# Reordered opening, whole-partition stack DMAs, masked keys on VectorE and expert sums on GpSimd in a fused attention and expert layer

### What does this kernel compute?

```python
xn = layernorm(x)                                   # x: (4, 512, 128) float32
x  = x + local_attention(xn) + ffn(xn)

# local_attention: 16 heads of 8, chunks of 16 tokens, once in place and once with dilation 3
q, k, v = heads(xn @ Wq.T + bq), heads(xn @ Wk.T + bk), heads(xn @ Wv.T + bv)
out = softmax(q k^T * SCALE) v                      # per chunk
local = linear(local_out + atrous_out, Wo, bo)

# ffn: latent causal attention over 512 tokens, then experts
y = xn + mla(rmsnorm(xn))                           # 16 heads of 8, half of each with rotary
n = rmsnorm(y)
shared   = silu(n @ Wg_s) * (n @ Wu_s) @ Wd_s
w        = normalised top 2 of 7 of sigmoid(n @ W_router + bias)
combined = sum_e w[:, e] * (silu(n @ Wg_r[e]) * (n @ Wu_r[e])) @ Wd_r[e]
ffn      = y + shared + combined
```

### What does the change do?

- The plan runs WF before the transpose XT(0, 1). For batch 0 LN writes xr directly from x, and VectorE makes xn only after the folded weights. The statistics of batch 0 come after the memsets on VectorE, and GpSimd's first root after its memsets.
- The split of the queries of batch 0 into three parts moves to VectorE. Each part is stored as soon as it is there for batch 0. The stores read every second partition, each part by a broadcast, and the order of the terms differs.
- Two DMAs of 112 rows each replace four DMAs of 48 rows in the reload of a batch's stacks. The rows between the two slots are filled once in DRAM, which has room for two batches in place of four.
- The four masked keys of GpSimd move to VectorE. GpSimd keeps the copies of k_part and q_part.
- In DOWN, ScalarE writes the weighted tiles to SBUF (in the room of q_part), and GpSimd adds all four to x in one operation. VectorE does neither.
- Short matmuls of the identity run ahead of three steps of the opening (14, 8 and 6), in place of six at the start.

```diff
-STORES = (((0, 3, 0), (3, 2, 0), (5, 1, 0)),
-          ((0, 3, 0), (3, 2, 1), (5, 1, 2)))
+STORES = ((slice(0, 3), slice(3, 5), slice(5, 6)), (slice(1, 6, 2), slice(0, 5, 4), slice(2, 3)))
 SLOT = 64
 SHIFT_ROW = TERMS * HD
 STACK_ROWS = SHIFT_ROW + 2
+FILL = SLOT - SHIFT_ROW
...
+WARM = {("WF",): 14, ("XT", 0, 1): 8, ("MA", 0, 0): 6}
...
-    steps = first[:1] + lead[:1] + [("WF",)] + lead[1:] + [("ST", 0)]
+    steps = first[:1] + [("WF",)] + lead + [("ST", 0)]
...
-        w_mla = sb("w_mla", [P, 2, 2, 2, HD, H // 2])
+        w_mla = sb("w_mla", [P, 2, 2, HD, H // 2, 2])
...
+        weighted = [q_part[:, n].rearrange("p a n -> p (a n)")[:, 0:S].rearrange("p (i d) -> p i d", i=NT) for n in range(2)]
...
-        parts_dram = nc.dram_tensor("parts_dram", [B, 2, 2, TERMS, HD * H // 2, S], BF16, kind="Internal").ap()
+        parts_dram = nc.dram_tensor("parts_dram", [2, 2, 2, SLOT, H // 2 * S], BF16, kind="Internal").ap()
...
-        STACK_IN = 16 * 4
+        STACK_IN = 16 * 2
...
+            for n in range(2):
+                for side in range(2):
+                    sp.dma_start(parts_dram[n, side, 0, SHIFT_ROW:, :],
+                                 rows_dram[FILL * side:FILL * side + FILL, :]).then_inc(rows_out, 16)
             for b in range(2):
-                for hp in range(2):
-                    row = SLOT * hp + SHIFT_ROW
-                    sp.dma_start(k_stack[b][row:row + 2, :, :],
-                                 rows_dram[0:2, :].rearrange("o (a n) -> o a n", n=S)).then_inc(k_ones_in[b], 16)
+                row = SLOT + SHIFT_ROW
+                sp.dma_start(k_stack[b][row:row + 2, :, :],
+                             rows_dram[0:2, :].rearrange("o (a n) -> o a n", n=S)).then_inc(k_ones_in[b], 16)
...
-                    sp.wait_ge(split_ready, 2 * b + side + 1)
-                    for hp in range(2):
-                        for t0, nt, part in STORES[side]:
-                            rows = slice(SLOT * hp, SLOT * hp + SLOT)
-                            src = parts[rows, side, part:part + nt, :]
-                            if side:
-                                src = parts[rows, side, part:part + 1, :].broadcast_to((SLOT, nt, S))
-                            sp.dma_start(parts_dram[b, side, hp, t0:t0 + nt].rearrange("t p n -> p t n"),
-                                         src).then_inc(parts_out[side], 16)
+                    if b >= 2:
+                        sp.wait_ge(stacks_in[b % 2], STACK_IN * (b // 2))
+                    for part in range(3):
+                        if b or part == 2:
+                            sp.wait_ge(split_ready, 2 * b + side + 1)
+                        else:
+                            sp.wait_ge(rounded[side], part + 1)
+                        terms = STORES[side][part]
+                        nt = len(range(*terms.indices(TERMS)))
+                        for hp in range(2):
+                            to = parts_dram[b % 2, side, hp, 0:SHIFT_ROW, :].rearrange("(t d) (a n) -> (d a) t n", d=HD, n=S)
+                            sp.dma_start(to[:, terms, :], parts[hp::2, side, part:part + 1, :]
+                                         .broadcast_to((SLOT, nt, S))).then_inc(parts_out[side], 16)
                 if kind == "ST":
                     if b >= 2:
                         wait_full(sp, ("E", b - 2, GROUP_ORDER[-1], NT - 1, 0))
+                    else:
+                        sp.wait_ge(rows_out, 16 * 4)
                     for side in range(2):
                         sp.wait_ge(parts_out[side], 16 * 6 * (b + 1))
-                        for hp in range(2):
-                            src = parts_dram[b, side, hp].rearrange("t (d a) n -> (t d) (a n)", d=HD)
-                            rows = slice(SLOT * hp, SLOT * hp + SHIFT_ROW)
-                            dst = q_stack[b % 2][rows, :, :] if side else k_stack[b % 2][rows, :, :]
-                            sp.dma_start(dst.rearrange("p a n -> p (a n)"), src).then_inc(stacks_in, 16)
+                        dst = (q_stack if side else k_stack)[b % 2]
+                        src = parts_dram[b % 2, side].rearrange("h r n -> (h r) n")
+                        sp.dma_start(dst[0:SLOT + SHIFT_ROW].rearrange("p a n -> p (a n)"),
+                                     src[0:SLOT + SHIFT_ROW, :]).then_inc(stacks_in[b % 2], 16)
...
             link(nc.gpsimd.memset(half[:], 0.5))
-            root(1, range(1))
             link(nc.gpsimd.memset(k_part[:], 0.0))
             link(nc.gpsimd.memset(q_part[:], 0.0))
             nc.gpsimd.memset(v_rows[:], 1.0).then_inc(v_rows_set, 1)
             pool.wait_ge(v_rows_set, 1)
+            root(1, range(1))
...
-                        pool.wait_ge(heads_in, 16)
                         if b:
                             wait_full(pool, ("LS", b - 1, NLU - 1))
-                    nc.gpsimd.tensor_scalar(k_diag[:, :, n, :], k_part[:], head_mask[:, n:n + 1], None,
-                                            ALU.mult).then_inc(k_diag_by_pool, 1)
-                    pool.wait_ge(k_diag_by_pool, KD_PARTS * b + n + 1)
...
-                if step[0] == "MB" and step[1] == 0:
-                    side = step[2]
-                    pool.wait_ge(rounded, 2 * side + 1)
-                    nc.gpsimd.tensor_tensor(rest[:], rot[:, side, :], parts[:, side, 0, :],
-                                            ALU.subtract).then_inc(rest_ready, 1)
-                    pool.wait_ge(rounded, 2 * side + 2)
-                    pool.wait_ge(rest_ready, side + 1)
-                    nc.gpsimd.tensor_tensor(parts[:, side, 2, :], rest[:], parts[:, side, 1, :],
+                if step == ("MB", 0, 0):
+                    pool.wait_ge(rounded[0], 1)
+                    nc.gpsimd.tensor_tensor(rest[:], rot[:, 0, :], parts[:, 0, 0, :], ALU.subtract).then_inc(rest_ready, 1)
+                    pool.wait_ge(rounded[0], 2)
+                    pool.wait_ge(rest_ready, 1)
+                    nc.gpsimd.tensor_tensor(parts[:, 0, 2, :], rest[:], parts[:, 0, 1, :],
                                             ALU.subtract).then_inc(split_ready, 1)
-                    pool.wait_ge(split_ready, side + 1)
+                    pool.wait_ge(split_ready, 1)
+                if step[0] == "DOWN":
+                    _, c, e = step
+                    tb = slice(c * NT, (c + 1) * NT)
+                    if e == 0:
+                        pool.wait_ge(summed, c + 1)
+                    wait_drained(pool, step)
+                    link(nc.gpsimd.tensor_tensor(x[:, tb, :], x[:, tb, :], weighted[down_no[step] % 2], ALU.add))
+                    pool.sem_inc(added, 1)
...
-                elif kind == "MB" and b == 0:
-                    side = step[2]
-                    act.wait_ge(rot_ready, side + 1)
-                    nc.scalar.copy(parts[:, side, 0, :], rot[:, side, :]).then_inc(rounded, 1)
-                    act.wait_ge(rest_ready, side + 1)
-                    nc.scalar.copy(parts[:, side, 1, :], rest[:]).then_inc(rounded, 1)
+                elif step == ("MB", 0, 0):
+                    act.wait_ge(rot_ready, 1)
+                    nc.scalar.copy(parts[:, 0, 0, :], rot[:, 0, :]).then_inc(rounded[0], 1)
+                    act.wait_ge(rest_ready, 1)
+                    nc.scalar.copy(parts[:, 0, 1, :], rest[:]).then_inc(rounded[0], 1)
...
+                elif kind == "DOWN":
+                    _, c, e = step
+                    n = down_no[step]
+                    wait_full(act, step)
+                    if n > 2:
+                        act.wait_ge(added, n - 2)
+                    else:
+                        wait_full(act, ("LS", B - 1, NLU - 1))
+                    if e == 0:
+                        act.wait_ge(picked, c + 1)
+                    down = bank[:].rearrange("p (i d) -> p i d", i=NT)
+                    if e == 0:
+                        ins = nc.scalar.activation(weighted[n % 2], down, ACT.Copy, scale=0.5)
+                    else:
+                        for i in range(NT):
+                            ins = nc.scalar.activation(weighted[n % 2][:, i, :], down[:, i, :], ACT.Copy,
+                                                       scale=expert_w[:, c * NT + i, e - 1:e])
+                    drained_by(ins, step)
...
-            begin_statistics(range(1))
+            nc.vector.memset(bank_c[:], 0.0)
             for bank in banks["M"]:
                 nc.vector.memset(bank[:], 0.0)
-            nc.vector.memset(bank_c[:], 0.0)
             nc.vector.memset(xnT[:, :, S:], 0.0)
             nc.vector.memset(attnT[:, S:], 0.0).then_inc(set_up, 1)
+            begin_statistics(range(1))
...
-                    nc.vector.memset(w_mla[:, :, 1, :, 0:HH, :], 0.0)
+                    for side in range(2):
+                        nc.vector.memset(w_mla[:, side, 1, 0:HH].rearrange("p d a e -> p (d a e)"), 0.0)
                     for e in range(2):
```

(96 more changed lines are left out.)

### What did one profiled run look like?

The page is one execution under the profiler, slowest core; times in us unless marked ns, Lnnn a source line. Parts: engine busy times, 40 slices in busy tenths (PEclk is TensorE's granted clock), DMA queues, the critical chain, the costliest instruction groups (busy, mean ns, idle before and its releaser), DMA issues.

```text
span 476.4 us, 11792 instructions
## 1 busy us (share of the span) xinstructions
PE 373.4 (78%) x4528; PEld 217.1 (46%) x4528; DVE 315.1 (66%) x960; ACT 192.6 (40%) x358; POOL 133.4 (28%) x134
## 2 busy tenths in 40 slices
PE   2661589929399998389798679788889999898894
PEld 2321255415146654236454346455444655454552
DVE  6470476826358788456787736786872688888786
ACT  5035024714356648146355614344666322122120
POOL 5159813884300049830024930000010000100000
PEclk9687589987879999879999959899999999999799
DMA  7049101105711120910305810113000000000000
GB/s 217 0 99 199 48 3 33 60 1 134 132 28 60 34 59 23 189 26 3 88 21 117 137 26 3 32 49 89 2 3 2 1 0 23 1 22 2 4 18 24
DMA packets 27270, 23.98 MB, mean 50 GB/s; under 512 B 11944, under 2 KB 25512, under 8 KB 26440
## 3 DMA queue, kind: packets, MB, share of 16 engines
q1 hardware_dynamic: 27216, 23.24, 21.8%
HBM read 13.10 MB, written 9.99 MB: 48 GB/s over the span
## 4 chain that ended last, share of the span: by engine, by line
PE 37%; DVE 32%; POOL 13%; issue 12%; ACT 3%; DMA 1%; SPq 1%; DVEq 1%; POOLq 0%; ACTq 0%
POOL k_diag L662 8%; DVE x L1088 6%; PE bank_B L1123 6%; PE bank_c L1220 6%; DVE k_diag L1068 4%; DVE k_diag L1073 4%; DVE differences L940 3%; PE bank_A L1259 3%; PE bank_B L1313 3%; PE bank_M L1166 2%; DVE s_loc L961 2%; DVE row_max L958 2%; PE bank_B L1129 2%; PE bank_M L1267 2%; PE bank_M L1244 1%
## 5 line engine op out<-in xcount | busy, mean ns | idle before, releaser
L808 ACT ACTIVATE p_mla<-bank_B 128x512 f32<-128x512 f32 (+1 forms) x176 | 96.1, 562 | 111.2 <-PE bank_B L1129 110.1
L940 DVE CUSTOM_DVE_ANT_0 differences<-masks,bank_A 128x512 bf16<-128x512 bf16 (+1 forms) x128 | 79.0, 617 | 59.0 <-PE bank_A L1106 50.1
L1123 PE MATMUL bank_B<-q_stack,k_stack 50*128 50x512 bf16 (+3 forms) x256 | 67.6, 320 | 30.8 <-issue 15.5
L1106 PE MATMUL bank_A<-k_stack,q_stack 48*128 48x512 bf16 (+3 forms) x256 | 68.2, 326 | 12.3 <-DMA q_stack<-parts_dram 9.6
L1313 PE MATMUL bank_B<-xrT,k_diag 128*128 128x512 f32 x128 | 66.4, 624 | 7.0 <-DVE k_diag L1068 6.0
L1123 PEld LDWEIGHTS bank_B<-q_stack,k_stack 50*128 50x128 bf16 x256 | 20.2, 97 | 82.3 <-issue 49.1
L1129 PE MATMUL bank_B<-masks 64*128 64x64 bf16 (+1 forms) x512 | 53.3, 211 | 0.0
L662 POOL TENSOR_SCALAR k_diag<-k_part,head_mask 128x1088 f32<-128x1088 f32 x16 | 48.7, 3042 | 10.5 <-PE bank_A L1259 8.8
L1220 PE MATMUL bank_c<-p_mla,v_mla 128*9 128x128 f32 (+3 forms) x512 | 48.5, 452 | 2.3 <-ACT p_mla L808 1.8
L1129 PEld LDWEIGHTS bank_B<-masks 64*128 64x128 bf16 x512 | 42.3, 100 | 14.6 <-issue 2.7
L608 POOL TENSOR_TENSOR nrm<-nrm,half 128x4 f32<-128x4 f32 (+2 forms) x6 | 10.0, 1659 | 133.7 <-DVE nrm L1020 128.6
(11 more groups left out here) (142 smaller groups left out, 597.0 us busy)
## 6 DMA issues: line engine op xcount, KB each, us to landing
parts_dram<-parts SPq DMA_DIRECT2D x16, 192.0 KB, 2.8
k_stack<-parts_dram SPq DMA_DIRECT2D x8, 384.0 KB, 6.3
q_stack<-parts_dram SPq DMA_DIRECT2D x8, 384.0 KB, 8.5
v_dram<-v_rows SPq DMA_DIRECT2D x4, 648.0 KB, 4.1
parts_dram<-parts SPq DMA_DIRECT2D x16, 128.0 KB, 2.8
v_diag<-v_dram SPq DMA_DIRECT2D x32, 45.0 KB, 2.1
v_diag<-v_dram SPq DMA_DIRECT2D x32, 36.0 KB, 2.0
x<-in_x SPq DMA_DIRECT2D x4, 256.0 KB, 6.5
```

Source lines behind the costliest of these rows:

```text
L808: drained_by(nc.scalar.activation(p_of(n)[:, m:m + len(heads), 0:w], src, ACT.Exp, scale=SCALE), step)
L940: drained_by(nc.vector.tensor_tensor_reduce(differences[:, 0:w], masked16[:, S - w:], bank[:, 0:w], -1.0, -NEG, ALU.add, ALU.min, dst), step)
L1106: return nc.tensor.matmul(bank_of(step)[:, n * w:(n + 1) * w], q_stack[b % 2][rows, h % 8, i * P:(i + 1) * P], k_stack[b % 2][rows, h % 8, ...
L1123: nc.tensor.matmul(bank_of(step)[:, m * w:(m + 1) * w], k_stack[b % 2][rows, h % 8, j * P:(j + 1) * P], q_stack[b % 2][rows, h % 8, j * P: ...
```

### What were the times without the change?

| | value |
|---|---|
| time, median of 3 runs | 479.27 us (476.62 to 479.85) |
| profiled execution, its own time | 478.25 us |
| its span | 476.4 us |
| TensorE matmul (PE) busy | 373.4 us, 78% |
| VectorE (DVE) busy | 315.1 us, 66% |
| ScalarE (ACT) busy | 192.6 us, 40% |
| GpSimd (POOL) busy | 133.4 us, 28% |
| share of the chain that ended last | PE 37%, DVE 32%, POOL 13%, issue 12% |

### What was predicted before the run?

A serial chain was taken to bound the opening, late masked keys to hold TensorE only partly in the middle, and VectorE to pace the experts. 479.3 - 13 (opening) - 1 (middle) - 8 (experts) = 457 us, range 445 to 470 us.

### What happened to the run time?

Change in run time: -7.2%.

The changed kernel took 445.2 us in the median of 4 runs (439.52 to 446.06), against 478.42 us. The ratio is 0.928, with a 95% interval of 0.920 to 0.937: 33 to 34 us faster, where 22 us were forecast.

A forecast was written before the change was run, and what follows sets the result against it.

The forecast's parts named there:

- The direction: Whole kernel: faster by over 1% at chance 0.92, within 1% at 0.05, slower by over 1% at 0.03.
- the middle: Middle: GpSimd loses 12 passes, VectorE gains 12 of about 1.2 us; gain and cost nearly even, 1 us gained.
- The opening: Before the first local scores: masked keys moved, xr made and weights folded earlier; 13 us counted, limited by the reloaded stacks.
- the experts: Expert stage: VectorE, busy 61.4 of 76 us, paces TensorE; moving the weighted sums off it gains 8 us.
- the order of the opening: Opening: making xr without waiting for xn and folding the weights earlier takes away a few microseconds more.
- The price on VectorE: Masked keys: about 0.9 ns an element from VectorE's rows, so 1.2 us for a pass of 1088.
- the masked keys as the main part: Opening: four on VectorE take 4.8 us beside copies and ScalarE's four; stage shrinks from 16.8 us to about 5 us.
- the stacks become the wait that ends last: Opening: the reloaded stacks end last once the masked keys move, so only 13 us is counted.
- TensorE then sets the pace: Expert stage: gate and up matmuls of 634 ns and DOWN tiles set the pace; most of 12.5 us idle goes.

### Why the forecast missed the size of the gain

The direction was right and the time was not. The forecast was 457 us, and the kernel took 445.2 us, at the lower edge of the range. The step that failed is the middle: the prediction set the 12 masked keys that GpSimd loses against the 12 that VectorE gains and called it nearly even, 1 us won. The middle, from the first local scores of batch 0 to the last attention product, won 8.7 us net in the two traces: 17.7 us up to the last local scores of batch 3, less 9.0 us lost behind them. The opening won 15.9 us where 13 us were counted, and the experts 8.6 us where 8 us were.

**The main cause of the gain.** The largest single part is the move of the masked keys from GpSimd to VectorE. It acts through a queue. Moved alone, in the kernel before, it made the program about 12.7 us faster (ratio 0.973, 0.970 to 0.977) and took 15.1 us out of the stretch from the first to the last local scores. With the keys put back alone for batches 1 to 3 in the changed kernel, the same stretch took 15.4 us more. The time grew by only 4 us then (449.4 us), since a slow stretch behind it, told below, was absent; with the keys of all batches put back it grew by 11 us. The expert sums are worth 7.9 us in the traces (put back alone, 453.3 us) and the order of the opening 8.0 us before the first score (put back alone, 456.1 us).

**Why 3 us passes cost so much.** The prediction counted them as work. What mattered was what waited behind them. This is the chain of waits of the kernel before at the end of the local attention of batch 0 (start us, us, what):

```profile
98.06 3.05 POOL k_diag L662
...
102.18 0.62 POOL parts L703
...
102.88 1.16 POOL rest L704
...
104.09 0.62 POOL parts L705
...
104.78 1.16 POOL parts L706
...
106.02 0.70 DVE rest L924
106.72 0.02 issue
106.75 0.69 DVE rot L927
107.44 0.20 DVE attnT L988
107.64 0.14 issue
107.78 2.05 PE bank_M L1296 x8
```

GpSimd finishes its fourth masked key, and only then splits the next batch's keys. VectorE's next rotary product goes to the scratch tile `rest`, which the split uses, so it sits idle for 8.4 us until the split is done, and the small addition that the output projection needs (L988) stands behind it. TensorE stalls 8.6 us, from 99.1 to 107.8 us.

A late split also makes the stores and the reload late, and then TensorE stands still before the scores of the next batch. The code makes these scores wait for the reload, and the profile labels the wait "issue". Total, number and longest in us, before and after:

```profile
PE bank_B L1123 <- issue: 15.5, 2, 8.7
...
PE bank_B L1168 <- issue: 6.5, 2, 4.6
```

These are TensorE's waits by kernel, in us:

| kernel | output projection, batch 0 | scores, batch 1 | scores, batch 2 | first local scores, batch 3 | latent values, for VectorE |
|---|---|---|---|---|---|
| before | 8.6 | 6.7 | 8.7 | 1.8 | 1.1 |
| before, masked keys on VectorE | 0.5 | 7.3 | 4.6 | under 0.5 | 3.6 |
| changed | 0.6 | 4.6 | 1.9 | under 0.5 | 3.6 |
| changed, masked keys of batches 1 to 3 on GpSimd | 0.6 | 4.7 | 8.0 | 6.3 | 1.1 |
| changed, reload in four DMAs | 0.6 | 6.4 | 4.4 | under 0.5 | 3.6 |

The masked keys account for most of the stall before batch 2, where two of them stand ahead of the split of the queries, and for the wait of batch 3. They don't account for the stall before batch 1, which is 6.4 us instead of 4.6 us with four DMAs. The 8.6 us stall has two cures: it is gone with the keys alone moved, and it stays away in the changed kernel with the keys back. There, with the local attention of batch 0 earlier in the plan, VectorE's addition for the output projection runs at 86.8 us, ahead of the rotary product at 92.0 us, while in the kernel before it ran behind that product (107.4 and 106.0 us).

**The stalls also cost clock.** Here is the stall before batch 2 in the kernel before, and what followed, as busy times by stretch (length, PE, PEld, DVE, ACT, POOL, PEclk, DMA share, GB/s):

```profile
195.20:198.70 3.50, 0.03 (x1) 0.00 (x0) 0.69 (x1) 0.00 (x0) 3.11 (x5) 1.00 1.00 176
198.70:209.00 10.30, 5.04 (x27) 1.76 (x27) 2.32 (x7) 2.65 (x5) 3.35 (x4) 0.50 0.35 60
```

TensorE does nothing for 3.5 us while the reload fills the DMA engines, and the granted clock then falls to the lower of its two levels, 1.2 GHz, for 10.3 us, of which 5 us are work. The Trainium skill, "TensorE: Matmul & The Clock Gate", section "What's actually happening", says that the throttled state is the default and that activity releases it; these rows agree, at 0.50 after the stall. From the mean clock between the first and the last local scores, 0.89 before and 0.94 after, the time at half clock is about 58 us of 263.3 us and 29 us of 245.6 us (twice the missing share times the length). The prediction had no term for this. It is the smaller part: TensorE was busy for 4.2 us less on about the same matmuls (211.78 and 207.61 us), and idle for 13.5 us less, which together are the 17.7 us.

**The price on VectorE was too high.** A masked key was estimated at 1.2 us from rows of other forms. It measured 0.99 us in the mean and 0.91 us in the median. The Trainium skill, "VectorE: DVE Perf Modes", section "Mode 2×_2P — use both read ports for one tensor", says that a float32 operation of one tensor and a scalar, source and result in SBUF, runs at twice the rate of one of two tensors. The rows agree in direction: 1088 elements in 0.91 us against 512 elements of two tensors in 0.69 us. VectorE is busier between the first and the last local scores, 185.64 us against 173.38 us. In one place that held TensorE, before the latent values of batch 2:

```profile
PE bank_M L1217 <- DVE lat_room L1067: 3.6, 1, 3.6
```

Two masked keys stand shortly ahead of the operation it waits for, and one of them took 1.76 us. This wait is 3.6 us in all five traces with these keys on VectorE and 1.1 us in the three with them on GpSimd. It is small beside what the move won.

**What hid a part of it.** Between the last score block and the last attention product the changed kernel ran 20.5 us at half clock:

```profile
319.40:322.20 2.80, 2.80 (x26) 2.07 (x29) 1.13 (x6) 1.82 (x5) 0.00 (x0) 1.00 0.05 9
322.20:342.70 20.50, 20.50 (x109) 8.22 (x103) 5.01 (x29) 9.15 (x17) 0.00 (x0) 0.50 0.01 1
```

TensorE was busy throughout, so this cost 7.9 us: the stretch took 34.8 us instead of the 26.9 us of the kernel before. The clock fell here in the traces with the sums, the reload or the opening's order put back. It didn't fall in those with masked keys on GpSimd, nor in the kernel before with only the masked keys moved. In all eight traces, of both kernels and six variants, TensorE's busy time in the 17 us ahead of that point was alike, 15.0 us, so what decides the fall stays open. It isn't the move of the masked keys by itself, since that move alone left the clock at 1.00 there.

**The opening: near in size, wrong in its shares.** The prediction counted 13 us, with the masked keys as the main part (16.8 us to about 5 us) and the order as "a few microseconds". The opening won 15.9 us. The first score moved by 10.5 us, from 47.9 to 37.4 us, and the order of the opening alone is worth 8.0 us of that. The masked keys are worth 6.2 us in the changed kernel, where the first local scores went from 38.7 to 44.9 us with them back on GpSimd, but only 2.2 us in the kernel before. There the stacks let the first score start only at 47.9 us, and five score matmuls stood between it and the local scores at 54.6 us, so the keys alone couldn't win the 12 us counted for them. The wait from the first score to the local scores fell from 6.6 us to 3.9 us with the keys alone moved, and to 1.4 us in the changed kernel, whose plan leaves two such matmuls there. What the earlier place alone is worth, and what the short matmuls of the identity are worth, wasn't measured. That the stacks become the wait that ends last held: their landing at 37.31 us releases the first score.

**The expert stage: right in size, in part another way.** The prediction said that the sums leave VectorE, that TensorE then sets the pace and loses most of its idle time, and that this is worth 8 us. The stage went from 101.1 to 92.5 us. With the sums alone put back on VectorE it took 100.4 us. TensorE's idle time in the stage fell only from 13.1 to 9.2 us, not by most of it; its busy time on the same 396 matmuls fell from 88.0 to 83.3 us, for which the prediction had no term. Matmul ends are modelled in the profile, so how the win splits between the two isn't settled.

**The new DMAs.** With each reload as four DMAs again the time was 0.935 (0.927 to 0.943) of that of the kernel before, against 0.928 (0.920 to 0.937) for the changed kernel. The difference is not resolved in the time. In the traces two DMAs of 112 rows took 1.3 to 1.8 us less from issue to scores than four of 48 rows, and the stalls before batches 1 and 2 were 1.8 and 2.5 us shorter. The new stores alone weren't tried.

### What carries over to other kernels?

Before you weigh the work that leaves an engine against the work that arrives elsewhere, follow that engine's own order: what stands behind the operation, and who waits for that? An engine that is busy 28% of the time can still hold the program, if a slow operation sits in its queue ahead of a short one on which a store, a reload and another engine's next step depend. Where TensorE stalls, price the stall with the granted clock of the stretch that follows it.

### What did the runs show of the hardware?

- ScalarE's weighted copy of a 128x128 float32 tile out of PSUM, with the weight read per partition, took 370 ns, so the four of an expert take 1.5 us, and GpSimd's sum of 128x512 took 1274 ns. Both fitted beside TensorE's work of an expert.
- One pass over 128x1088 float32 took 3.04 us on GpSimd and 0.91 us in the median on VectorE, with a spread from 0.77 to 1.76 us. The one of 1.76 us ran beside passes of GpSimd, of which two casts took 1.04 and 0.99 us where the others took 0.61 us.
- The granted clock fell for 20.5 us at the same point of the work in four of the eight traces, 6.2 to 6.4 us behind the last score block, and in the other four not at all, with TensorE's busy time ahead of it alike.
